# Degree histogram moved from the preparation to the first routing stage, and 66 more columns of edges placed by TensorE

### What does this kernel compute?

```python
x = x + L0_gnn(layernorm(x), edges)   # attention over edges: softmax per source node, weighted sum
x = x + L0_ffn(layernorm(x))          # mixture of 8 experts, top 2
x = x + L1_gnn(layernorm(x), edges)   # two graph convolutions, needs the degrees:
#   deg = segment_sum(ones, dst, N); dis = where(deg > 0, rsqrt(max(deg, 1)), 0)
#   out = segment_sum(h[src] * (dis[src] * dis[dst])[:, None], dst, N) + b
x = x + L1_ffn(layernorm(x))          # mixture of 8 experts, top 1 with capacity
```

### What was edited?

The degree count leaves `prepare`. The ranking there keeps lane and block of every destination as 16-bit values (`to_lane`, `to_block`, two copies), and after the first routing is worked out VectorE makes from them one-hots of lanes and of blocks, both 16-bit with the 8 columns innermost, which TensorE multiplies into the degrees; the order is unrolled. The rows for the slots are now normalized by ScalarE (one activation with scale and offset each), and GpSimd reads the targets where the routing left them. XP falls from 490 to 424: 406 columns of list A are placed by TensorE instead of 340, and 425 instead of 491 go by GpSimd. The widths of the ranking's chunks follow.

```diff
-WIDTHS = (64, 192, 234, 256, 86)
+WIDTHS = (64, 180, 180, 256, 152)
...
-XP = 490
+XP = 424
...
-            def count(i, p, first, last):
-                pe.wait_ge(s_hot_l, i * 2 + (p + 1))
-                for j in range(HC8):
-                    c = i * (2 * HC8) + (p * HC8 + j)
-                    ins = nc.tensor.matmul(ps_deg, hot_l[p][:, j, :], r.eq[:, 0:NB, bass.ds(c, 1)],
-                                           start=first and j == 0, stop=last and j == HC8 - 1)
-                ins.then_inc(s_hist, 1)
-
-            loops = EW // (2 * HC8)
-            count(0, 0, True, False)
-            count(0, 1, False, False)
-            with pe.Fori(1, loops - 1) as i:
-                for p in range(2):
-                    count(i, p, False, False)
-            count(loops - 1, 0, False, False)
-            count(loops - 1, 1, False, True)
...
             def extra_b():
-                line.step(v.tensor_single_scalar(m.place_b[:, :, 2], dst[:], P - 1, ALU.bitwise_and))
+                line.link(v.tensor_single_scalar(m.place_b[:, :, 2], dst[:], P - 1, ALU.bitwise_and))
+                line.step(v.tensor_copy(m.to_lane[:], m.place_b[:, :, 2]))
+                line.step(v.tensor_copy(m.to_block[:], r.blk[:]))
                 line.link(v.tensor_copy(m.place_b[:, :, 1], src[:]))
...
-            def mark(i, p, counted):
-                cols = bass.ds(i * (2 * HC8) + p * HC8, HC8)
-                if counted is not None:
-                    dve.wait_ge(s_hist, counted)
-                v.tensor_tensor(hot_l[p][:], m.lane_row[:].unsqueeze(1).to_broadcast([P, HC8, P]),
-                                m.place_b[:, cols, 2].unsqueeze(2).to_broadcast([P, HC8, P]), ALU.is_equal)\
-                    .then_inc(s_hot_l, 1)
-
-            for p in range(2):
-                mark(0, p, None)
-            with dve.Fori(1, EW // (2 * HC8)) as i:
-                for p in range(2):
-                    mark(i, p, i * 2 + (p - 1))
-            dve.wait_ge(s_hist, EW // HC8)
-            ch.at(0, 2)
-
-            ch.link(v.tensor_scalar(deg[:], ps_deg, 1.0, None, ALU.add))
-            dve.sem_inc(s_var, 1)
-            dve.wait_ge(s_sd, 2)
-            ch.link(v.memset(m.dis[:], 0.0))
-            ch.end(1)
-            ch.at(0, 5)
-            rsqrt_finish(nc, ch, m.dis_nodes, ddr[:], deg[:], dtmp[:])
-            ch.end(1)
...
+        lanes = cx.sb("lanes", [P, P, HC8], BF16)
+        blocks = cx.sb("blocks", [P, NB, HC8], BF16)
+        is_lane = [xT[p][:].bitcast(BF16).rearrange("p (l c) -> p l c", c=HC8) for p in range(2)]
+        is_block = [cx.sb(f"is_block{p}", [P, NB, HC8], BF16) for p in range(2)]
+        deg, root, dtmp = cx.var[:, 0:NB], cx.sd[:, 0:NB], cx.half[:, 0:NB]
...
-            scatter_rows(pool, m.slots, xs, idx, 2, s_xs, s_sent, s_pass)
+            for t in range(NB):
+                lanes_t = LAST if t == NB - 1 else P
+                pool.wait_ge(s_xs, t + 1)
+                pool.sem_inc(s_pass, 1)
+                for k in range(2):
+                    pool.indirect_dma_start(
+                        out=m.slots, out_offset=bass.IndirectOffsetOnAxis(ap=m.out0.scatter[k][0:lanes_t, t:t + 1], axis=0),
+                        in_=xs[t % XS][0:lanes_t, :], in_offset=None).then_inc(s_sent[t % XS], 16)
+            for s in range(XS):
+                pool.wait_ge(s_sent[s], len(range(s, NB, XS)) * 32)
...
+            for n in range(PARTS):
+                pe.wait_ge(s_marked, n + 1)
+                for k in range(HC8):
+                    ins = nc.tensor.matmul(ps_deg[:], is_lane[n % 2][:, :, k], is_block[n % 2][:, :, k],
+                                           start=n == 0 and k == 0, stop=n == PARTS - 1 and k == HC8 - 1)
+                ins.then_inc(s_hist, 1)
...
+            act.wait_ge(s_ready, 1)
+            for t in range(NB):
+                if t >= XS:
+                    act.wait_ge(s_sent[t % XS], t // XS * 32)
+                nc.scalar.activation(xs[t % XS][:], m.x[:, t * D:(t + 1) * D], ACT.Identity, scale=gain[:, t:t + 1],
+                                     bias=offset[:, t:t + 1]).then_inc(s_xs, 1)
+            act.wait_ge(s_deg, 1)
+            nc.scalar.activation(root, deg, ACT.Sqrt).then_inc(s_root, 1)
...
+                ch.step(v.tensor_copy(lanes[:], m.lane_row[:].unsqueeze(2).to_broadcast([P, P, HC8])))
+                ch.step(v.tensor_copy(blocks[:], m.lane_row[:, 0:NB].unsqueeze(2).to_broadcast([P, NB, HC8])))
+                ch.link(v.scalar_tensor_tensor(offset[:], cx.mean[:], -1.0, gain[:], ALU.mult, ALU.mult))
...
-            stage_rows(nc, dve, m.x, cx.mean, gain, xs, idx, m.out0, 2, s_xs, s_sent)
+            dve.sem_inc(s_ready, 1)
+
+            for n in range(PARTS):
+                if n >= 2:
+                    dve.wait_ge(s_hist, n - 1)
+                cols = slice(n * HC8, (n + 1) * HC8)
+                v.tensor_tensor(is_lane[n % 2], lanes[:], m.to_lane[:, cols].unsqueeze(1).to_broadcast([P, P, HC8]),
+                                ALU.is_equal)
+                v.tensor_tensor(is_block[n % 2][:], blocks[:], m.to_block[:, cols].unsqueeze(1).to_broadcast([P, NB, HC8]),
+                                ALU.is_equal).then_inc(s_marked, 1)
+            dve.wait_ge(s_hist, PARTS)
+            ch.at(0, 2)
+            ch.link(v.tensor_scalar(deg, ps_deg[:], 1.0, None, ALU.add))
+            dve.sem_inc(s_deg, 1)
+            dve.wait_ge(s_root, 1)
+            ch.link(v.memset(m.dis[:], 0.0))
+            ch.end(1)
+            ch.at(0, 5)
+            rsqrt_finish(nc, ch, m.dis_nodes, root, deg, dtmp)
+            ch.end(1)
```

More of the change, by code:

```diff
@@ L1366, in prepare @@
         blank = cx.sb("blank", [P, WIDE])
[L1367 to L1371, removed]
         empty = Arena(m.big, m.planes_at, BIG).take([P, CUT_A.NTW, 2], I32)
@@ L1392, in prepare @@
         to = [tx.sb(f"to{p}", [P, NT], F16) for p in range(2)]
-        ps_deg = shared[:, 0:NB]
         s_zero, s_edges, s_x, s_w = cx.sem("zero"), cx.sem("edges"), cx.sem("x"), cx.sem("w")
@@ L1402, in prepare @@
         s_store = cx.sem("store")
-        s_hot_l, s_hist = cx.sem("hot_l"), cx.sem("hist")
         s_hot, s_held, s_to, s_moved = cx.sem("hot"), cx.sem("held"), cx.sem("to"), cx.sem("moved")
@@ L1489, in _ @@
             project.scalar(act)
-            act.wait_ge(s_var, 2)
-            nc.scalar.activation(ddr[:], deg[:], ACT.Sqrt).then_inc(s_sd, 1)
             def hold(n, p, ahead):
@@ L1660, in first_mixture_route @@
         xs = [cx.sb(f"xs{s}", [P, D]) for s in range(XS)]
-        idx = [cx.sb(f"idx{s}", [P, 2], I32) for s in range(XS)]
+        offset = cx.sb("offset", [P, TL])
+        lanes = cx.sb("lanes", [P, P, HC8], BF16)
[3 more added lines that the diff above has]
+        deg, root, dtmp = cx.var[:, 0:NB], cx.sd[:, 0:NB], cx.half[:, 0:NB]
+        ps_deg = cx.pb("ps_deg", [P, NB])
+        s_marked, s_hist, s_deg, s_root = cx.sem("marked"), cx.sem("hist"), cx.sem("deg"), cx.sem("root")
+        s_ready = cx.sem("ready")
+        PARTS = EW // HC8
         s_w, s_keep = cx.sem("w"), cx.sem("keep")
@@ L1780, in normalize_again @@
                 dve.wait_ge(s_sd, 2)
-                ch.at(0, 6)
+                ch.at(0, 9)
                 rsqrt_finish(nc, ch, gain[:], cx.sd[:], cx.var[:], cx.half[:])
                 ch.link(v.tensor_tensor(gain[:], gain[:], cx.rstd[:], ALU.mult))
+                ch.step(v.tensor_copy(lanes[:], m.lane_row[:].unsqueeze(2).to_broadcast([P, P, HC8])))
+                ch.step(v.tensor_copy(blocks[:], m.lane_row[:, 0:NB].unsqueeze(2).to_broadcast([P, NB, HC8])))
+                ch.link(v.scalar_tensor_tensor(offset[:], cx.mean[:], -1.0, gain[:], ALU.mult, ALU.mult))
                 ch.end(1)
             route(nc, dve, ch, m, r, 2, CAP_NONE, MT0, m.out0, s_z, s_ez, s_both, s_prefix, normalize_again)
-            stage_rows(nc, dve, m.x, cx.mean, gain, xs, idx, m.out0, 2, s_xs, s_sent)
+            dve.sem_inc(s_ready, 1)
[17 more added lines that the diff above has]
+            ch.end(1)
 def load_kept(sp, m, s_first, s_rest):
@@ L2329, in program @@
             m.place_b = hx.sb("place_b", [P, EW, 3], I32)
+            m.to_lane = hx.sb("to_lane", [P, EW], BF16)
+            m.to_block = hx.sb("to_block", [P, EW], BF16)
             with ExitStack() as inner:
```

### What does the profiler show before the change?

How to read it: one execution, slowest core, us unless ns; L and a number is a source line. 1 busy time by engine, 2 the same in 40 slices (tenths; PEclk the granted TensorE clock), 3 DMA queues, 4 the chain that set the end, 5 groups by cost and what they waited for, 6 DMA issues and landing times. The chain is left out here.

```text
span 6291.9 us, 107871 instructions
## 1 busy us (share of the span) xinstructions
PE 4862.5 (77%) x22727; PEld 3369.1 (54%) x22728; DVE 3144.1 (50%) x9155; ACT 1669.8 (27%) x3820; POOL 4153.9 (66%) x4332
## 2 busy tenths in 40 slices
PE   5688978888888709999937777877678778844699
PEld 3454337777777608999933333333233333313698
DVE  7687765555555521111155555555455555565354
ACT  0004745555555305555500000000100000001454
POOL 5777767777777567777766777777577777731211
PEclk7767989999999659999966666666566666655899
DMA  6100014433345522111153333333533333334210
GB/s 201 42 1 1 1 42 108 107 107 107 108 107 100 143 82 69 36 38 38 34 166 95 105 105 105 105 105 105 117 105 105 105 105 105 105 54 144 76 34 26
DMA packets 304704, 541.08 MB, mean 86 GB/s; under 512 B 99147, under 2 KB 203817, under 8 KB 303952
## 3 DMA queue, kind: packets, MB, share of 16 engines
q0 software_dynamic: 186448, 395.78, 23.9%
q1 hardware_dynamic: 102880, 130.25, 6.3%
q10 hardware_dynamic: 15264, 13.90, 0.6%
HBM read 443.44 MB, written 97.91 MB: 86 GB/s over the span
## 5 line engine op out<-in xcount | busy, mean ns | idle before, releaser
L851 PE MATMUL conv_ps_o<-all_big 128*128 128x256 f32 x3520 | 1779.6, 617 | 487.7 <-DMA all_big<-table,all_big 235.3
L523 POOL DMA_INDIRECT all_big<-table,all_big x1760 | 1667.0, 947 | 614.9 <-issue 535.5
L851 PEld LDWEIGHTS conv_ps_o<-all_big 128*128 128x128 f32 x3520 | 797.2, 278 | 1469.7 <-DVE all_big L862 1095.8
L871 DVE TENSOR_TENSOR all_big<-all_big,conv_ps_o 128x256 f32 x1760 | 741.1, 421 | 1091.8 <-PE conv_ps_o L851 1000.9
L538 POOL DMA_INDIRECT all_big<-table,all_big x928 | 889.1, 958 | 311.0 <-issue 254.1
L197 POOL DMA_INDIRECT list_b<-first_place_b x831 | 807.7, 972 | 320.1 <-issue 261.1
L197 POOL DMA_INDIRECT list_a<-all_big x491 | 490.7, 999 | 200.2 <-issue 154.4
L670 ACT ACTIVATE all_big<-all_big 128x128 f32<-128x128 bf16 x928 | 493.9, 602 | 322.2 <-PE att_ps_o L624 322.1
L862 DVE TENSOR_SCALAR all_big<-all_lane_row,all_big 128x128 f32<-128x128 f32 x1760 | 524.4, 298 | 15.0 <-issue 14.8
L624 PE MATMUL att_ps_o<-all_big 128*128 128x257 f32 x1856 | 487.7, 409 | 32.5 <-DVE all_big L785 32.2
L785 DVE SCALAR_TENSOR_TENSOR all_big<-all_big,att_ps_o 128x257 f32 x464 | 224.3, 483 | 379.2 <-ACT all_big L686 138.9
(11 more groups left out here) (336 smaller groups left out, 6189.3 us busy)
## 6 DMA issues: line engine op xcount, KB each, us to landing
all_big<-table,all_big POOLq DMA_INDIRECT x2688, 2.8
slots<-pre_blank SPq DMA_DIRECT2D x1, 13568.0 KB
ea_x<-slots SPq DMA_DIRECT2D x106, 128.0 KB
results<-ea_y ACTq DMA_DIRECT2D x106, 128.0 KB
list_b<-first_place_b POOLq DMA_INDIRECT x831, 2.1
table<-all_big SPq DMA_DIRECT2D x50, 256.0 KB
all_big<-in_e0w SPq DMA_DIRECT2D x1, 8192.0 KB, 40.4
all_big<-in_e0w SPq DMA_DIRECT2D x2, 4096.0 KB, 34.5
```

The costliest lines, as they stand in the source:

```text
L523: pool.indirect_dma_start(out=rows[s][:, j, :], out_offset=None, in_=table, in_offset=bass.IndirectOffsetOnAxis(ap=records[:, u * G + j, 0 ...
L851: ins = nc.tensor.matmul(ps_o[p][:], onehot[p][:, j, :], rows[s][:, j, :], start=j == 0, stop=j == G - 1)
L871: v.tensor_tensor(acc, acc, ps_o[s % 2][:], ALU.add).then_inc(s_acc, 1)
```

### How fast was the old version?

| | before |
|---|---|
| time, median of 3 runs | 6302.11 us (6298.29 to 6302.15) |
| the profiled execution's own time / its span | 6293.63 us / 6291.9 us |
| PE / VectorE (DVE) / GpSimd (POOL) / ScalarE (ACT) busy | 77% / 50% / 66% / 27% |
| mean granted TensorE clock | 0.775 of full speed |
| count, 104 marks of 8 columns | first starts at 389.2 us, last at 526.3 us |
| placing on TensorE, 340 columns | first matmul at 532.7 us, last at 870.3 us |
| GpSimd's scatter of list A, 491 DMAs | first at 51.6 us, last at 696.1 us |
| rows to the slots, 98 DMAs | first at 2221.2 us, last at 2344.4 us |

### Faster or slower?

Faster: a run takes 1.0% less time than it did.

The changed kernel takes 6234.85 us (median of 4 runs, 6231.2 to 6236.55) against 6300.89 us for the kernel before in the same comparison (4 runs): 66 us less, a ratio of 0.9899 with a 95% interval of 0.9887 to 0.9912. The profiled spans are 6291.9 us before and 6232.3 us after, with mean granted clocks of 0.775 and 0.786.

A forecast was written before the change was run, and what follows sets the result against it. Two chains, VectorE with TensorE and GpSimd, bound the preparation; GpSimd's 98 DMAs set the routing's time. Terms -74 + 13 + 2 = -59 us gave 6243 us, range 6222 to 6264 us.

The forecast's parts named there:

- The preparation: Preparation stage: both chains shrink, and it ends about 74 us earlier, on the side of TensorE.
- The danger named: Placing in the preparation: clock might stay at 0.50, about 1.8 us a column, 731 us for 406, kernel about 6550 us.
- The count beside the scatter of rows: First routing: 832 products at 0.15 to 0.17 us make the count outlast GpSimd's scatter by 3 to 20 us, likely 13.
- The term that was missing: First routing: GpSimd's 98 DMAs were taken at 123 us as before, with no slowing beside the count.
- The copies added to VectorE's chain ahead of the rows: VectorE before the rows' scatter: new copies and offset start the rows some 2 us later.
- the routing's share: First routing: the count hanging over the scatter adds likely 13 us to the kernel.

### Why was the prediction nearly right, and which step of it was wrong?

The main cause of the 66 us is that both chains of the preparation became shorter together, so that it ended 79 us sooner: TensorE and VectorE lost the 141 us of the degree count and gained 65 us of placing (406 columns of list A by one-hot products instead of 340), GpSimd lost 66 DMAs. Neither half does it alone. With the count moved but GpSimd's 490 columns kept the kernel took 6300.87 us against 6291.83 us before, since GpSimd then went on to 865 us while TensorE was done at 730 us; with the 66 columns moved but the count kept it took 6357.15 us, since the placing then ran to 940 us.

- The preparation: the prediction had its end 74 us earlier, with the placing as the later chain. Measured 79.4 us, from the load of list A at 878.7 us before and 799.3 us after. A column's placing cost 402.9 / 406 = 0.992 us, as taken from before. The few us more come from the other chain, which was the later one before: GpSimd's last DMA ended 3.6 us after the start of the last matmul.
- The danger named, a granted clock that stays at 0.50 for the placing, did not come: from 390 to 531 us the clock was 0.98, where the count had shown 0.50. It rose with the placing, as it had in the kernel before.
- The count beside the scatter of rows: this is the step that failed. The prediction had the count hang over the scatter by 3 to 20 us, likely 13, because TensorE would need 0.15 to 0.17 us a product. It needed (2244.4 - 2140.1) / 832 = 0.125 us, at the pace of one part of 8 columns per 1.0 us to which VectorE's one-hots and the products waited for each other, and 0.095 us when TensorE had nothing to wait for; the count was done 36 us before the scatter's last DMA. The prediction named two figures that are no price of such a product: the longer weight load, 0.144 us, though loads overlap (eight took 0.73 us in the changed kernel), and the pace of the count before, 0.167 us, in which VectorE's comparisons have a large part: two of them filled 2.36 us of each 2.68 us there, the time of 16 products.
- The term that was missing: the prediction kept GpSimd's scatter at 123 us. It took 139.7 us, since each indirect DMA issued beside VectorE's one-hots took 1.20 us on average instead of 0.96. The cause is VectorE's one-hots, shown by taking away each of the count's two parts: with TensorE's products cut to one of eight the DMAs took 1.445 us, and with VectorE's one-hots left out 0.960 us and the scatter 123.2 us, while TensorE's products ran without a pause.

These two errors cancelled almost exactly: 13 us expected for the count hanging over, 16.5 us found in the slower scatter. The copies added to VectorE's chain ahead of the rows, put at 2 us, cost nothing that shows: the rows started 80.6 us earlier, a little more than the preparation gained. So the sum was -59 us and the measurement -66 us, within the range, but the routing's share was right by luck.

What VectorE and GpSimd contend for is not seen in a trace. The Trainium skill, SBUF — State Buffer, section "Who interferes with whom", says that a VectorE instruction with two inputs in SBUF contends with a GpSimd instruction that reads SBUF. The comparisons here have two such inputs, and GpSimd's DMAs read their targets from SBUF; the measured 1.445 against 0.960 us agree with it, and so does the run with the one-hots compared from float32 tables, 1.308 us. In its section "Summary: rules for kernel authors" the Trainium skill says that the second one to issue waits until the first is done; no trace here shows at which instant a DMA gets through, so that is neither confirmed nor refuted. The section "Who interferes with whom" of the Trainium skill also infers that such a comparison leaves the making of DMA descriptors alone; the indirect DMAs measured here were held up nevertheless, and whether in the reading of their targets or in the making of descriptors is not shown.

Some 6 us stay open. The experts' first load in the loop starts 64.3 us earlier and the profiled span is 59.6 us shorter, while the medians differ by 66 us. The profiled execution of the kernel before was itself 7 us below its median, and runs of the changed kernel lie up to 5 us apart, so the two traces show 60 of the 66 us; what makes executions of one kernel differ by this much is not shown. The run without one-hots was 77 us faster than before, 11 us more than the change itself, where its trace shows the scatter 16.5 us shorter; the two come from different comparisons (the kernel before took 6291.83 us in one and 6300.89 us in the other) and their intervals overlap (0.9856 to 0.9896 and 0.9887 to 0.9912).

### What carries over to other kernels?

Where a stage ends with the later of two chains, look for the work that can leave each of them at the same time: here moving the count alone gave 9 us more, moving columns alone 65 us more, and both together 66 us less. Work that is hidden beside an engine that issues DMAs is not free because the engines differ: price the issuing engine with its partner busy (here 1.2 us instead of 0.96 for each DMA), and take that price from a run or a stretch with the same instruction beside it at the same pace. For a pipelined product take the pace and not the time of its load, and see first which engine sets that pace.

### What was not expected of the hardware?

- GpSimd's indirect DMA took 0.960 us with VectorE idle, 1.013 us beside the placing's comparisons with a scalar, 1.20 us beside 16-bit comparisons of two tensors with short gaps, 1.445 us beside the same without gaps, and 1.308 us beside their float32 form without gaps.
- These means are no fixed price of a DMA: GpSimd came into step with VectorE's loop. With VectorE idle it issued a DMA every 1.26 us (0.96 us and 0.30 us to the next). Beside the float32 one-hots it issued one every 1.61 us (mean of 74), the time of one part of 8 columns; beside the 16-bit ones without gaps one every 1.75 us (mean of 51), the time of two parts. First the run with float32 tables, then the run with one product of eight (start us, us):

```profile
2182.41 1.31 POOL L1651 DMA_INDIRECT slots<-all_big,all_out_scatter  x1 [0.30 <-issue]
2184.02 1.31 POOL L1651 DMA_INDIRECT slots<-all_big,all_out_scatter  x1 [0.30 <-issue]
...
2182.80 1.21 DVE L1780 TENSOR_TENSOR all_big<-ra_lanes,first_to_lane 128x1024 bf16<-128x1024 f32 x1
2184.42 1.20 DVE L1780 TENSOR_TENSOR all_big<-ra_lanes,first_to_lane 128x1024 bf16<-128x1024 f32 x1
```

```profile
2180.72 1.45 POOL L1651 DMA_INDIRECT slots<-all_big,all_out_scatter  x1 [0.30 <-issue]
2182.47 1.45 POOL L1651 DMA_INDIRECT slots<-all_big,all_out_scatter  x1 [0.30 <-issue]
...
2180.63 0.69 DVE L1780 TENSOR_TENSOR all_big<-all_big,first_to_lane 128x1024 bf16<-128x1024 bf16 x1
2181.51 0.69 DVE L1780 TENSOR_TENSOR all_big<-all_big,first_to_lane 128x1024 bf16<-128x1024 bf16 x1
2182.38 0.69 DVE L1780 TENSOR_TENSOR all_big<-all_big,first_to_lane 128x1024 bf16<-128x1024 bf16 x1
```

- In the changed kernel four DMAs went with six parts, 6.05 us (2181.1 to 2187.2 us). TensorE's products held VectorE up there by about 0.17 us every second part; with one product of eight VectorE had no such waits, and the scatter took 148.1 us instead of 139.7.
- The float32 count before slowed GpSimd's DMAs of list A little: 1.032 us each from 430 to 500 us, as the first row of the trace before shows. With 0.30 us to the next DMA that is 1.33 us, the time of one of VectorE's comparisons with its share of the wait for products there (2.68 us for two, the other rows), so this fits the same reading. Why GpSimd falls into step was not tried.

```profile
L197 POOL DMA_INDIRECT list_a<-all_big x52 | 53.7, 1032 | 17.2 <-issue 17.2
...
439.63 2.36 DVE L1600 TENSOR_TENSOR all_big<-all_lane_row,first_place_b 128x1024 bf16<-128x1024 f32 x2 [0.32 <-PE pre_shared L1454]
442.31 2.36 DVE L1600 TENSOR_TENSOR all_big<-all_lane_row,first_place_b 128x1024 bf16<-128x1024 f32 x2 [0.32 <-PE pre_shared L1454]
```
